# Moving side jobs to other slots in a two-layer graph attention kernel on eight cores

## The edit

Only the tables of slots are changed; every instruction's shape and the number of instructions of each kind stay, except that one more copy of turned probabilities of the last group goes to VectorE instead of ScalarE (`LAST_ON_ACT` names five distinct slots after, six before). `SPLIT_ATTENDED` are the slots of ScalarE's rounding of the attended values, `BIAS_SLOTS` those of VectorE's second half of layer 1's bias, `NORM_SLOT` and `NORMED_SLOT` those of the layer norm's statistics and of its four row blocks (for a finished unit of layer 0 and of layer 1). `LAST_WEIGH_AT` places, within the last group's 16 slots, the two halves of the weighing of the group before it (turned, moved) and the copy of their sum; `LATE_COPY_AT` are ScalarE's slots for the first two copies of the last group's own sums.

```diff
--- before.py
+++ after.py
@@ -43,49 +43,49 @@
 
 SCHEDULES = {
     (0, 0): [
-        ("v", "own", 0, 3), ("v", "own", 1, 3), ("v", "own", 2, 7), ("v", "own", 3, 7),
-        ("k", "own", 1, 8), ("q", "own", 1, 9), ("q", "own", 2, 13), ("k", "own", 2, 16),
-        ("v", "next", 0, 27), ("q", "next", 0, 31), ("v", "next", 1, 33), ("k", "next", 0, 35),
-        ("v", "next", 2, 36), ("q", "next", 1, 41), ("k", "next", 1, 45), ("v", "next", 3, 46)],
+        ("v", "own", 0, 0), ("v", "own", 1, 1), ("v", "own", 2, 4), ("v", "own", 3, 4), ("k", "own", 1, 8),
+        ("q", "own", 1, 9), ("q", "own", 2, 13), ("k", "own", 2, 16), ("v", "next", 0, 28),
+        ("q", "next", 0, 31), ("k", "next", 0, 32), ("q", "next", 1, 32), ("v", "next", 1, 36),
+        ("v", "next", 2, 37), ("k", "next", 1, 43), ("v", "next", 3, 44)],
     (0, 1): [
-        ("q", "own", 2, 0), ("r", "post", 0, 6), ("k", "own", 2, 12), ("r", "post", 1, 13),
-        ("r", "post", 2, 13), ("w", "post", 0, 20), ("w", "post", 1, 20), ("w", "post", 2, 22),
-        ("w", "post", 3, 22), ("x", "next", 0, 31), ("x", "next", 1, 32), ("x", "next", 2, 32),
-        ("k", "next", 0, 32), ("k", "next", 1, 33), ("q", "next", 0, 34), ("v", "next", 0, 37),
-        ("v", "next", 1, 37), ("q", "next", 1, 41), ("v", "next", 2, 46), ("v", "next", 3, 46)],
+        ("q", "own", 2, 1), ("r", "post", 0, 4), ("k", "own", 2, 12), ("r", "post", 1, 13),
+        ("r", "post", 2, 13), ("w", "post", 0, 18), ("w", "post", 1, 20), ("w", "post", 2, 21),
+        ("w", "post", 3, 22), ("x", "next", 0, 30), ("x", "next", 1, 31), ("x", "next", 2, 32),
+        ("k", "next", 0, 34), ("q", "next", 0, 36), ("v", "next", 0, 36), ("q", "next", 1, 38),
+        ("k", "next", 1, 41), ("v", "next", 1, 42), ("v", "next", 2, 46), ("v", "next", 3, 46)],
     (1, 0): [
-        ("q", "own", 2, 3), ("k", "own", 2, 4), ("r", "post", 0, 8), ("r", "post", 1, 12),
-        ("r", "post", 2, 13), ("w", "post", 0, 19), ("w", "post", 1, 22), ("w", "post", 2, 22),
-        ("w", "post", 3, 22), ("x", "next", 0, 31), ("x", "next", 1, 32), ("x", "next", 2, 32),
-        ("v", "next", 0, 34), ("v", "next", 1, 35), ("k", "next", 0, 36), ("v", "next", 2, 39),
-        ("q", "next", 0, 43), ("k", "next", 1, 45), ("v", "next", 3, 46), ("q", "next", 1, 46)],
+        ("q", "own", 2, 0), ("k", "own", 2, 4), ("r", "post", 0, 8), ("r", "post", 1, 12),
+        ("r", "post", 2, 14), ("w", "post", 0, 19), ("w", "post", 1, 20), ("w", "post", 2, 22),
+        ("w", "post", 3, 22), ("x", "next", 0, 32), ("x", "next", 1, 32), ("x", "next", 2, 32),
+        ("v", "next", 0, 35), ("q", "next", 0, 35), ("k", "next", 0, 36), ("v", "next", 1, 36),
+        ("v", "next", 2, 43), ("k", "next", 1, 45), ("v", "next", 3, 46), ("q", "next", 1, 46)],
     (1, 1): [
-        ("q", "own", 2, 3), ("k", "own", 2, 18), ("n", "post", 0, 18), ("n", "post", 1, 20),
-        ("n", "post", 2, 25), ("n", "post", 3, 28), ("m", "own", 0, 43), ("m", "own", 1, 45)],
+        ("q", "own", 2, 3), ("k", "own", 2, 18), ("n", "post", 0, 21), ("n", "post", 1, 25),
+        ("n", "post", 2, 28), ("n", "post", 3, 30), ("m", "own", 0, 42), ("m", "own", 1, 45)],
 }
 
 
-SPLIT_ATTENDED = (12, 14, 15)
-
-BIAS_SLOTS = (37, 38, 46, 47)
-
-NORM_SLOT = (23, 32)
-
-NORMED_SLOT = (26, 33)
+SPLIT_ATTENDED = (13, 14, 15)
+
+BIAS_SLOTS = (37, 38, 45, 47)
+
+NORM_SLOT = (24, 32)
+
+NORMED_SLOT = (26, 36)
 
 WEIGH_AT = (7, 11)
 
 O_COPY_AT = 12
 
-LAST_WEIGH_AT = (3, 5, 9)
+LAST_WEIGH_AT = (2, 7, 8)
 
 LATE_AT = (41, 42, 47)
 
-LATE_COPY_AT = (44, 46)
+LATE_COPY_AT = (41, 42)
 
 DVE_LAG = 1
 
-LAST_ON_ACT = (34, 35, 36, 38, 41, 46)
+LAST_ON_ACT = (35, 36, 36, 39, 40, 46)
 
 HEADS = ((2, 3, 0, 1), (0, 1, 2, 3))
```

## The computation

```python
# layer 0, q/k/v from x (512 nodes, 384 features), 12 heads of 32
scores = einsum(q, k) * 384**-0.5 + (adj + adj)
p = softmax(where(row_nonzero, scores, -inf)); p = nan_to_num(p)
x = layernorm(x + (einsum(p, v) @ Wo.T + bo))
# layer 1, q/k/v from that x
scores = einsum(q, k) / 32**0.5 + beta * adj
scores = where(adj > 0, scores, -9e15)
x = layernorm(x + einsum(softmax(scores), v))
```

## Baseline

| what | value |
|---|---|
| time, 3 runs | 311.74, 313.08 and 313.2 us, median 313.08 us |
| the profiled execution | span 309.8 us on the slowest core (core 1); all cores 305.6 to 309.8 us |
| TensorE matmul busy | 282.1 us (91%) |
| VectorE busy | 237.4 us (77%) |
| ScalarE busy | 227.4 us (73%) |
| GpSimd busy | 105.2 us (34%) |
| chain that ended last | PE 58%, DVE 10%, SPq 10%, ACT 10%, issue 6%, DMA 6% |

### One profiled run, no edit

The page is one execution under the profiler, slowest core; times in us unless marked ns, Lnnn a source line. Parts: engine busy times, 40 slices in busy tenths (PEclk is TensorE's granted clock), DMA queues, the critical chain, the costliest instruction groups (busy, mean ns, idle before and its releaser), DMA issues.

```text
span 309.8 us, 6467 instructions; the slowest of 8 cores (305.6 to 309.8 us)
## 1 busy us (share of the span) xinstructions
PE 282.1 (91%) x2180; PEld 189.9 (61%) x2180; DVE 237.4 (77%) x646; ACT 227.4 (73%) x555; POOL 105.2 (34%) x80
## 2 busy tenths in 40 slices
PE   7789998999999879789999999987998999999990
PEld 7548764667665557457767656745766656546570
DVE  1285799796879978982669799998565599997794
ACT  3447799797888893773868899496667799996732
POOL 0393598021177227094045322103031400221031
PEclk9977999999999979957999999987999999997997
DMA  6990079683480571383204928038027407448202
GB/s 158 262 256 20 2 227 216 178 193 98 128 211 14 136 189 32 101 210 101 70 1 116 224 55 209 14 77 196 1 70 179 92 3 170 104 96 198 86 0 102
DMA packets 18688, 37.12 MB, mean 120 GB/s; under 512 B 4320, under 2 KB 10208, under 8 KB 18656
## 3 DMA queue, kind: packets, MB, share of 16 engines
q1 hardware_dynamic: 18656, 36.72, 47.3%
HBM read 12.06 MB, written 1.57 MB: 44 GB/s over the span
## 4 chain that ended last, share of the span: by engine, by line
PE 58%; DVE 10%; SPq 10%; ACT 10%; issue 6%; DMA 6%; ACTq 0%; DVEq 0%
PE ps_work L689 25%; PE ps_s L796 13%; SPq L478 9%; PE ps_work L804 8%; PE ps_work L835 6%; ACT minus_s L938 5%; PE ps_work L823 4%; DMA moved_probs<-swapped 3%; DMA oT<-in_L_gnn_Wk_dram 3%; DVE minus_s L1036 2%; DVE swapped L1068 2%; ACT turned_probs L952 1%; PE ps_work L720 1%; ACT xT_hi L930 1%; DVE live_row L1059 1%
## 5 line engine op out<-in xcount | busy, mean ns | idle before, releaser
L1036 DVE CUSTOM_DVE_ANT_0 minus_s<-ps_s,bias 128x512 f32<-128x512 f32 x192 | 122.8, 682 | 52.4 <-PE ps_s L796 37.0
L938 ACT ACTIVATE minus_s<-minus_s,minus_max 128x512 f32<-128x512 f32 x192 | 137.3, 716 | 34.8 <-DVE minus_max L1036 30.6
L796 PE MATMUL ps_s<-k_sb,q_sb 32*128 32x512 f32 x384 | 67.4, 666 | 3.0 <-DVE minus_max L1036 1.3
L804 PEld LDWEIGHTS ps_work<-ident,minus_s 128*128 128x128 f32 x416 | 48.6, 145 | 30.4 <-issue 16.6
L804 PE MATMUL ps_work<-ident,minus_s 128*128 128x128 f32 x416 | 61.4, 286 | 5.3 <-ACT minus_s L938 4.5
L952 ACT ACTIVATE turned_probs<-ps_work 128x512 f32<-128x512 f32 x92 | 53.7, 584 | 10.8 <-PE ps_work L804 10.8
L1068 DVE STREAM_TRANSPOSE swapped<-minus_s 128x512 f32<-128x512 f32 x88 | 57.0, 683 | 1.2 <-ACT minus_s L938 1.1
L938 ACT ACTIVATION_READ_ACCUMULATOR minus_s<-minus_s,minus_max 128x1 f32 x192 | 36.7, 191 | 0.0
L796 PEld LDWEIGHTS ps_s<-k_sb,q_sb 32*128 32x128 f32 x384 | 20.4, 187 | 23.1 <-issue 12.7
L576 POOL TENSOR_SCALAR bias<-raw 128x512 f32<-128x512 f32 x8 | 15.4, 1924 | 38.0 <-DMA raw<-in_adj_dram 22.5
L618 POOL TENSOR_TENSOR v_sb<-scratch,bv_row 128x512 f32<-128x512 f32 x12 | 15.1, 1288 | 28.9 <-ACT scratch L910 28.9
(11 more groups left out here) (100 smaller groups left out, 348.4 us busy)
## 6 DMA issues: line engine op xcount, KB each, us to landing
moved_probs<-swapped SPq DMA_DIRECT2D x176, 128.0 KB, 2.4
raw<-in_adj_dram SPq DMA_DIRECT2D x7, 512.0 KB, 4.6
x_rows<-in_x_dram SPq DMA_DIRECT2D x2, 768.0 KB, 7.5
out_dram<-x_rows SPq DMA_DIRECT2D x8, 192.0 KB, 2.2
turned_probs<-in_x_turned_dram SPq DMA_DIRECT2D x3, 256.0 KB, 6.2
scratch<-in_x_turned_dram SPq DMA_DIRECT2D x1, 768.0 KB, 6.1
turned_probs<-in_L_gnn_Wv_dram SPq DMA_DIRECT2D x1, 576.0 KB, 10.7
x_rows<-in_L_gnn_Wo_dram SPq DMA_DIRECT2D x1, 576.0 KB, 7.2
```

The lines of the kernel that those rows point to most:

```text
L796: pe.matmul(ps_s[:, t % GH, :], q_sb[rows, g, P * c:P * c + P], k_sb[rows, g, :], start=True, stop=True, tile_position=(HD * h, 0)).then_i ...
L804: mm = pe.transpose(to[:, P * kc:P * kc + P], probs[:, t // GH % HELD, t % GH, P * kc:P * kc + P], ident[:])
L938: act.activation(probs[:, t // GH % HELD, t % GH, :], minus_s[:, t // GH % HELD, t % GH, :], ACT.Exp, bias=minus_max[:, b % RING, c, h:h + ...
L1036: dve.tensor_tensor_reduce(minus_s[:, t // GH % HELD, t % GH, :], ps_s[:, t % GH, :], bias[:, 2 * half + c, :], -1.0, BIG, ALU.add, ALU.mi ...
```

## On the chip

Change in run time: -1.1%.

The changed kernel takes 308.94 us as the median of its four runs (309.31, 308.15, 320.09 and 308.56 us), against 313.1 us before. The ratio is 0.9889, with a 95% interval of 0.9846 to 0.9932, so it is faster by 1.1%, or about 3.5 us; the two medians by themselves lie 4.2 us apart.

What follows compares the result with a forecast made beforehand. The prediction held that no single engine bounds the kernel: TensorE is busy most of the span, VectorE and ScalarE alternating with it by wave. Its terms, -1.5 - 0.8 - 0.6 + 0.6 = -2.3 us, gave 310.8 us, range 306.5 to 315.5 us.

Steps and rivals of the forecast that it cites:

- Second unit, keys no longer right behind their input: Unit (0, 1), behind the three transposes: first key projection two slots later, others spread over three waves, 1.5 us gained.
- Last group's weighing two slots later: Last group: two slots more of slack for weighing moved probabilities, which starts when the DMA has landed, 0.8 us gained.
- Late copies and early transposes: Transposes in (0, 1) nearer the normalised rows, late ScalarE copies in front of exponentials: 0.6 us lost for both.
- Value projections at the very start: At the kernel's start, value projections fill the wait for the first exponentials, an estimated 0.6 us gained.
- The third unit a permutation: Unit (1, 0): jobs mostly permuted within the same waves, about zero.
- The rival: six projections in three waves of (0, 0): Fourth to second last waves hold six projections, not five; without gains about 316.5 us; chance of slower by over 0.5%: 0.24.

## Review

### Why the prediction was right in direction and too small

It forecast 310.8 us, a gain of 2.3 us, and faster as the likeliest; measured were 308.94 us and about 3.5 us. The main cause of the outcome is the last unit: with its slots changed alone the kernel took 0.9934 (0.9883 to 0.9985) of the time before, and of the 3.3 us by which a core's span fell in the profiled runs, 2.5 us fell in this unit. Three fifths of it (1.53 of 2.48 us) is the weighing of moved probabilities two slots later together with the two late copies on ScalarE before its last exponentials (ratio 0.9921 with only these moved, 0.9890 to 0.9951). Before, TensorE waited 1.78 us for the DMA of the moved probabilities with two turns ready behind the wait; with the weighing later it did the turns first and waited 0.42 us. And the transposes "m" of the last unit began 2.3 us earlier on core 0, because the late copy that frees their seat no longer stood behind ScalarE's last exponentials. The three units before gave the rest, 0.7 us by the start of the last unit, as what is left of +2.26, -3.63 and -0.08 us.

- *Second unit, keys no longer right behind their input, 1.5 us.* (A stretch is the time from a wave's first exponential to that of the next wave; the tenth of this unit is the one behind the transposes.) The place was right and the mechanism half named. The cost was less the slow 14 matmuls (5.47 us, partly at the half clock) than that the next wave's scores stood behind three projections: VectorE waited 6.2 us in one piece. The Trainium skill, page "PSUM — Partial Sum Buffer", section "Engine vs sequencer instructions", says that matmuls start and complete in program order, and the trace agrees: the scores came only behind the projections. With only the second unit's projections and transposes for the next unit moved, the tenth stretch fell from 13.71 to 6.93 us, the next two rose by 4.2, the one before rose by 1.2, and the unit gained 1.65 us, near the forecast. But the whole unit gained 3.6 us, and 4.0 us with all of its slots changed alone. The other 2.4 us came with its other side jobs (inverse sums, output projections) and two table entries, which the prediction put at nothing. Up to 1.0 us of such differences may be chance, since kernels that left this unit's slots alone differ by that much in it. Of the 4.0 us, 1.9 us was given back in the next unit, which grew from 72.76 to 74.62 us, and the span fell by only 1.05 us.
- *Last group's weighing two slots later, 0.8 us.* The size was right for the weighing alone: 0.75 us.
- *Late copies and early transposes, counted as a cost of 0.6 us.* The two halves went opposite ways. The transposes of (0, 1) did cost: a slot nearer to the normalised rows, TensorE waited 2.52 us for them instead of 1.81, and the ninth stretch grew by 1.2 us. (That its waits for these rows over the whole kernel fell from 3.1 to 2.5 us is because the transposes of the third unit, a slot later, no longer wait.) The late copies had the wrong sign. ScalarE does wait longer for TensorE at them (2.9 us against 1.7), but that wait was in the shadow, while the copy frees the seat that TensorE needs. Alone the copies gave 0.3 us, and together with the weighing 0.8 us more than the weighing alone.
- *Value projections at the very start, a gain of 0.6 us.* It didn't come. At the fifth wave of (0, 0) the kernel is 0.85 us late after the change, and 1.5 us late with only this unit's slots changed. By the ninth wave the delay is gone in both, so the term was near zero.
- *The third unit a permutation, zero.* It took 72.68 us after and 72.76 before, but for another reason than the one given. Its new slots are worth 2.1 us (with them undone it takes 74.76 us), and they pay back what the slots ahead of it cost.
- *The rival: six projections in three waves of (0, 0).* Counted by slot the three waves hold five where four stood; six and five include the one in the slot just ahead. It was real and stayed a partial loss. The unit became 2.26 us longer, and 2.5 us with its slots changed alone; the forecast's price was 3.4 us (2.7 us in the last four stretches). The sum of the forecast put it at nothing. It didn't decide the sign because the gains did come.

So the number came near partly by luck, by terms that missed in both directions: the first unit's loss, the third unit's gain, the second unit's other jobs and what is given back behind them were all left at nothing. What stays open is why the copies and the weighing together give 0.5 us more than apart, which of the last unit's other slots gives the last 0.95 us, which of the second unit's other jobs give its 2.4 us, and whether the two moved table entries or other jobs lengthen two stretches of the third unit by 1.1 us.

### What to carry to other kernels

A job's slot should be judged by what stands behind it in the same queue, not by its own length: three projections ahead of the scores stopped VectorE for 6.2 us, and two ready turns stood behind a wait of 1.78 us for DMA. Near the end, a copy that frees a buffer for the engine on the chain belongs ahead of the copying engine's other work, even if that engine then waits longer. A gain read in one stretch has to be followed to the end of the kernel: of 4.0 us made in the second unit 1.9 us was lost again in the third, and the span fell by 1.05 us.

### What the runs showed of the hardware that was not expected

Stretches without waits for a varying event repeat to 0.02 us between cores and runs at one granted clock, so that a change of 0.1 us in such a stretch can be read from one profile, where the timed runs need several to see 1 us. What varies is mostly the granted clock, but not it alone: the eleventh stretch of the last unit, in which the last moved probabilities land, took 4.98 to 6.85 us before on seven cores that all had a clock of 1.00. With the same instructions in (0, 1), kernels that left its slots alone took 79.35, 79.08, 78.58, 78.47 and 78.39 us there. In the third unit one stretch took 4.50 us at full clock and 5.8 or 6.8 us when the mean granted clock of the 16 us around it was 0.89 or 0.79, on cores that run the same program at the same time. A median over cores then depends on where their half-clock pieces fell: the tenth stretch of the third unit, with its old slots, took 8.62 us on one core and about 10.18 us on seven in one run, and 8.6 us on six in another.
